# The order of the matmuls inside an attention step, with Pool's sums and the matrix Z in buffers of their own

## The chip, the cores and the metric

The kernel runs on one core of a Trainium2 chip. The metric is the device time of one launch in microseconds. Before the change the median of three runs is 3412.9 us (3410.66 to 3431.38).

## What is computed

The input x has shape (8, 1024, 256): 8 batches of 1024 tokens. With xn the layer norm of x, the output is x + attention A(xn) + attention B(xn).

```python
# attention A: 8 heads, latent projections of width 32
c_q, c_kv = h_t @ W_DQ + b_DQ, h_t @ W_DKV + b_DKV
q = concat(c_q @ W_UQ + b_UQ, c_q @ W_QR + b_QR)      # per head
k = concat(c_kv @ W_UK + b_UK, h_t @ W_KR + b_KR)
attn = softmax(q @ k.T / sqrt(160)); o = attn @ (c_kv @ W_UV + b_UV)
out_A = o @ W_O + b_O
# attention B: 16 heads of width 16; pos is a mask of the tokens from a cosine
# similarity; the 5 first tokens are in both classes
x_pos, x_neg = attention over pos keys, attention over ~pos keys
tok_out = where(pos, x_pos, x_neg); reg_out = (x_pos + x_neg)[:5] * 0.5
out_B = concat(reg_out, tok_out) @ W_proj + b_proj
```

## The kernel before

Constants, layer norm, masks and the first operands are made in a prologue; then comes the loop over batches. A batch has 96 **steps**: 32 steps A (`STEPS_A`, four groups of eight) and 64 steps B (`STEPS_B`, eight groups of eight). A group is four heads and 512 queries, and a step takes one chunk of 128 keys of it. All arithmetic is fp32 or fp32r.

In a step TensorE (PE) issues, in the order of its one queue:

- the **scores** (`scores`, L1089 for A, L1092 for B): two pairs, each of two 512-column matmuls into one of the PSUM tiles `Sg[0]` and `Sg[1]`. ScalarE (ACT) takes each pair's exponential (L862). The scores of a pair wait for the exponential of the same pair one step earlier (`e_done`). In A a matmul contracts over 114 rows and so needs the full height of the array. In B it contracts over 52 rows, and the two of a pair lie in rows 0 to 63 (e=0) and 64 to 127 (e=1).
- the **values** (`values`, L1104) of the step before: four matmuls, each into 32 output rows of bank `O`.
- the **denominators** (`denominators`, L1118), in A alone and in every second step: Pool adds the probabilities of two steps (`add_pair`, L746) into the place of the first, and four matmuls with ones go into bank M[2].
- four **maxima** ("ma" L1002, contracting over 98 rows, or "mb" L1008, over 50 rows with e alternating 0, 1, 0, 1). They are scores for a later group, with a 512-column result in a bank `M`; VectorE (DVE) reduces each to its row maximum (L1310) and by that frees the bank. I call them u0 to u3 in the order in which a step has them. In A groups 0 and 1 they are ma, in A groups 2 and 3 and B groups 0 to 5 mb, and in B groups 6 and 7 ma (none there in the last batch).
- at most steps one or no **job**: "fa" (a fold: one transpose of the negated maxima, read by two small DVE operations L1318 and L1320), "vb", "va", "lat", "kt0", "kb", "kt1", "qk0" to "qk3" (projections for later stages), "po" (output projection), "rs", "rt", "rv" (the 5 first tokens).

Maxima and jobs take the banks `M[i]` in rotation: M[0] and M[1] while the denominators own M[2], all three from B step 3 on (`THREE`). `index` works the rotation out at build time; PE waits on `m_free[bank]` before it writes a bank again. So with three banks the fourth use waits for the first one's reader, and with two banks the third does.

The order is written out by hand. Each step has three lists of jobs, filled by `place` (maxima) and `jobs_a`, `jobs_b` (jobs). PE walks scores 0, list 0, scores 1, list 1, values, denominators, list 2. That gives these step orders before the change:

- A, ma: S0 u0 S1 u1 (job) u2 V (D) u3
- A, mb: S0 S1 (job) u0 u1 V (D) u2 u3
- B, mb: S0 u0 u1 S1 V u2 u3 (job)
- B, ma: S0 S1 u0 u1 V u2 u3 (job)

ACT also copies some jobs' results to `stg` (`fills`, L899), in the order of its queue, and waits there for the store of the `stg` contents before (`st_out`). Pool splits them (`do_split`) and the SP queue stores them (`store_fill`) and loads them back. The SP queue walks a fixed list by groups: `dens` (denominators out and back), `shift` (folded maxima into an operand row), loads, stores, `recs`.

Of the kernel before, what the change touches and what calls it, by code (L numbers as in the profile page):

```python
# [4 lines left out]
F32 = mybir.dt.float32  # L5
# [8 lines left out]
P = 128  # L14
NC = S // P
# [21 lines left out]
STEPS = STEPS_A + STEPS_B  # L37
FILLS = ("cq", "kt0", "kb", "kt1", "qk0", "qk1", "qk2", "qk3")
# [27 lines left out]
def place(s, at, kind, nxt):  # L66

    units = max_units(kind, nxt)
    for i in range(NC):
        step, (u0, u1, u2, u3) = s[at + i], units[4 * i:4 * i + 4]  # L70
        if kind == "b" and len(s) == STEPS_B:
            step[0] += [u0, u1]
            step[2] = [u2, u3] + step[2]
        elif kind == "a" and len(s) == STEPS_A:
            step[0] += [u0]
            step[1] = [u1] + step[1] + [u2]
            step[2] = step[2] + [u3]
        else:
            step[1] += [u0, u1]
            step[2] = [u2, u3] + step[2]  # L80


def jobs_b(more):


    s = [[[], [], []] for _ in range(STEPS_B)]
    for g in range(GB):
        if g + 1 < GB:
            s[g * NC + 1][2].append(("fa", "b", g + 1))
        elif more:  # L90
            s[g * NC + 1][2].append(("fa", "a", 0))
    s[6][2] += [("rs", 0), ("rs", 1)]
    s[10][2] += [("rt", 0), ("rt", 1)]
    s[13][2] += [("rv", 0)]
    for c, at in enumerate((45, 47, 53, 55)):
        s[at][2].append(("po", c))
    if more:
        s[14][2] += [("lat", 0), ("lat", 1)]
        s[18][2] += [("va", 0)]
        for at, name in ((20, "kt0"), (24, "kb"), (28, "kt1"), (34, "qk0"), (42, "qk1"), (50, "qk2"), (58, "qk3")):  # L100
            s[at][2].append((name, 0))
            s[at + 1][2].append((name, 1))
    for g in range(GB):
        if g + 2 < GB:
            place(s, g * NC, "b", g + 2)
        elif more:
            place(s, g * NC, "a", g + 2 - GB)
    return s


def jobs_a(first):

    s = [[[], [], []] for _ in range(STEPS_A)]
    for g in range(GA):
        s[g * NC + 1][1].append(("fa", "a", g + 1) if g + 1 < GA else ("fa", "b", 0))
    if first:
        for at, name in ((2, "qk0"), (5, "qk1"), (10, "qk2"), (13, "qk3")):
            s[at][1].append((name, 0))
            s[at + 1][1].append((name, 1))
    for c, at in enumerate((3, 4, 6, 8, 18, 20, 22, 26)):  # L120
        s[at][1].append(("vb", c))
    if not first:
        for c, at in enumerate((12, 13, 14, 15)):
            s[at][1].append(("po", 4 + c))
    for g in range(GA):
        if g + 2 < GA:
            place(s, g * NC, "a", g + 2)
        else:
            place(s, g * NC, "b", g + 2 - GA)
    return s  # L130
# [26 lines left out]
THREE = 3  # L157
# [64 lines left out]
def program(nc, ctx, io, out):  # L222
# [33 lines left out]
    with nc.sbuf_tensor("Z", [P, 2 * S], F32R) as z_:  # L256
        Z = z_
    PTx = sb("PTx", [P, 2, 4, HALF])
    VB = sb("VB", [P, NC, HB // 2, 3 * DB])
# [42 lines left out]
    Zb = Z[:, 0:2 * QB_ * 144].rearrange("p (i c) -> p i c", c=144)  # L302
# [40 lines left out]
    def probs(kind, k):  # L343

        if kind == "a":
            return (PT if k % 4 < 2 else PTx)[:, k % 2]
        return PT[:, k % 2]
# [54 lines left out]
    z_clear = sem("z_clear")  # L402
# [32 lines left out]
    def _(sp):  # L435
# [144 lines left out]
        def load_z(b):  # L580
# [3 lines left out]
            wait_apart(sp, z_clear, b + 1)  # L584
# [23 lines left out]
        def a_steps(n, b, before):  # L608
            for g in range(GA):
                if before and g == 0:  # L610
                    load_residual(b, 1)
                if g:
                    dens(n, "a", g - 1)
                elif before:
                    dens(b, "b", GB - 1)
                kind, nxt = ("a", g + 1) if g + 1 < GA else ("b", 0)
                shift(n, kind, nxt, a_spot(n, b, ("fa", kind, nxt)))
# [22 lines left out]
        def b_steps(b, last):  # L640
            n = b + 1
            for g in range(GB):
                if g:
                    dens(b, "b", g - 1)
                else:
                    dens(b, "a", GA - 1)
                if g + 1 < GB:
                    shift(b, "b", g + 1, b_spot(b, last, ("fa", "b", g + 1)))
                elif not last:
                    shift(n, "a", 0, b_spot(b, last, ("fa", "a", 0)))  # L650
# [45 lines left out]
    def _(pool):  # L696
        fills = [(ident[:, :], 0.0), (ones32[:, :], 1.0), (VB[:, :, :, :], 1.0), (latT[96:97, :], 1.0),
                 (one_row[:, :], 1.0), (zero[:, :], 0.0), (QA[96:P, :].bitcast(F32), 1.0), (KA[96:P].bitcast(F32), 0.0)]
# [37 lines left out]
        def clear_z(b):  # L736
            wait_apart(pool, dn_done, b * PAIRS + PAIRS)
            nc.gpsimd.memset(Z[:, 0:2 * QB_ * 144].bitcast(F32), 0.0).then_inc(z_clear, 1)

        def add_pair(n, i):  # L740

            k = 2 * i + 1
            wait_apart(pool, pv_done, n * STEPS + k)
            wait_apart(pool, e_done, n * (2 * STEPS) + (2 * k + 2))
            to = probs("a", k - 1)
            nc.gpsimd.tensor_tensor(to, to, probs("a", k), ALU.add).then_inc(summed, 1)  # L746
# [42 lines left out]
        def b_steps(b, last):  # L789
            n = b + 1  # L790
            clear_z(b)
# [27 lines left out]
    def _(act):  # L819
# [25 lines left out]
        def exps(n, k, kind):  # L845

            step = n * STEPS + k
            later = n > 0
            of_a = k if kind == "a" else k - STEPS_A
            if kind == "a" and of_a >= 4:  # L850

                act.wait_ge(pv_done, step - 3)
                act.wait_ge(summed, n * PAIRS + (of_a - 4) // 2 + 1)
                if of_a % 2 == 0:
                    act.wait_ge(dn_done, n * PAIRS + ((of_a - 4) // 2 + 1))
            elif kind == "b" and of_a < 2:
                act.wait_ge(dn_done, n * PAIRS + (PAIRS - 1))
            elif kind == "b" or (later and of_a < 2):
                act.wait_ge(pv_done, n * STEPS + (k - 1))
            for pair in range(2):  # L860
                act.wait_ge(s_full, n * (2 * STEPS) + (2 * k + pair + 1))
                nc.scalar.activation(probs(kind, of_a)[:, 2 * pair:2 * pair + 2, :],  # L862
                                     Sg[pair][:, :].rearrange("p (j s) -> p j s", j=2), ACT.Exp,
                                     scale=SCALE_A if kind == "a" else SCALE_B).then_inc(e_done, 1)
# [37 lines left out]
        def a_steps(n, b, before):  # L902
            slots = JOBS_A if before else JOBS_A0
            for k in range(STEPS_A):
                exps(n, k, "a")
                if k == 0 and before:
                    take_out(b, "b", GB - 1)
                if k and k % NC == 0:
                    take_out(n, "a", k // NC - 1)
                if k > NC and k % NC == 1:  # L910
                    take_dens(n, k // NC - 1)
                fills(sum(slots[k], []), lambda j: a_spot(n, b, j), n)

        def b_steps(b, last):
            slots = JOBS_LAST if last else JOBS_B
            for k in range(STEPS_B):
                exps(b, STEPS_A + k, "b")
                if k == 0:
                    take_out(b, "a", GA - 1)
                elif k % NC == 0:  # L920
                    take_out(b, "b", k // NC - 1)
                if k == 1:
                    take_dens(b, GA - 1)
                if k == 8:
                    act.wait_ge(sr_ready, b + 1)
                    nc.scalar.activation(SR[:, :], SR[:, :], ACT.Exp, bias=rmx[:, 1:2], scale=SCALE_B
                                         ).then_inc(pr_ready, 1)
                fills(sum(slots[k], []), lambda j: b_spot(b, last, j), b + 1)
# [10 lines left out]
    def _(pe):  # L939
# [134 lines left out]
        def scores(n, k, kind, pair):  # L1074
# [11 lines left out]
            for e in range(2):  # L1086
# [8 lines left out]
        def values(n, k, kind):  # L1095
# [6 lines left out]
            for jj in range(4):  # L1102
                lhs = VA[:, c, :] if kind == "a" else of_v(c, 4 * q + jj)
                last = mm(O[32 * jj:32 * jj + 32, :], lhs, probs(kind, k)[:, jj, :], start=(c == 0), stop=(c == NC - 1),  # L1104
# [3 lines left out]
        def denominators(n, b, i):  # L1108
# [8 lines left out]
            for jj in range(4):  # L1117
                last = mm(DN[32 * jj:32 * jj + 32, :], ones32[:, :], probs("a", 2 * i)[:, jj, :],  # L1118
# [11 lines left out]
        def a_steps(n, b, before):  # L1130
# [6 lines left out]
            for k in range(STEPS_A):  # L1137
                scores(n, k, "a", 0)
                some(k, 0)
                scores(n, k, "a", 1)  # L1140
                some(k, 1)
                if k:
                    values(n, k - 1, "a")
                elif before:
                    values(b, STEPS_B - 1, "b")
                if k >= 3 and k % 2 == 1:
                    denominators(n, b, (k - 3) // 2)
                some(k, 2)

        def b_steps(b, last):  # L1150
# [7 lines left out]
            for k in range(STEPS_B):  # L1158
                scores(b, k, "b", 0)
                some(k, 0)  # L1160
                scores(b, k, "b", 1)
                some(k, 1)
                if k:
                    values(b, k - 1, "b")
                else:
                    values(b, STEPS_A - 1, "a")
                if k == 1:
                    denominators(b, b, PAIRS - 1)
                some(k, 2)
# [6 lines left out]
        values(B - 1, STEPS_B - 1, "b")  # L1176
# [4 lines left out]
    def _(dve):  # L1181
# [203 lines left out]
        def a_steps(n, b, before):  # L1385
            slots = JOBS_A if before else JOBS_A0
            for k in range(STEPS_A):
                for j in (j for part in slots[k] for j in part):
                    job(j, a_spot(n, b, j), b if j[0] == "po" else n, b)
                if k % NC == NC - 1:  # L1390
                    if k >= NC:
# [79 lines left out]
```

## Time and profile before

| | |
|---|---|
| median of 3 runs | 3412.9 us |
| span of the profiled execution | 3409.3 us |
| PE / DVE / ACT / POOL busy | 90% / 66% / 50% / 31% |
| chain that ended last | PE 75%, DVE 16% |
| maxima's reductions (DVE, L1310) | 3072 x 683 ns |
| one batch | 383.3 us (first copy of `O` in A at 1157.89 and, three batches on, at 2307.85) |

The span runs from the first to the last instruction; the page gives no other time for that execution, and the lowest of the three runs is 1.4 us above it. In an answer of the timeline each row is a run of instructions of one line: its start, its length from the first start to the last end, and the count. What tells how long a thing holds PE is the difference of two starts, since the matmuls overlap.

### The profile page before, as it was taken

What the parts mean: (1) busy time and instruction counts of PE and PEld (TensorE: products, weight loads), DVE (VectorE), ACT (ScalarE), POOL (GpSimd) and SP (SyncE); (2) the same over time, 40 slices, a digit from 0 to 9 for tenths busy, and PEclk for the clock granted to TensorE, in tenths of its full rate; (3) what the DMA queues carried; (4) which work ended last, traced back from release to release, by engine and by line L of the source; (5) the groups of instructions that cost most, each with busy time, mean ns of one, the idle gap of its engine ahead of it and who ended that gap; (6) DMA issues with size and microseconds to landing.
All of it is one profiled execution on the core that took longest, in us unless ns stands there. A gap on an engine that the chain in (4) does not pass through costs nothing.

```text
span 3409.3 us, 47004 instructions
## 1 busy us (share of the span) xinstructions
PE 3051.9 (90%) x17538; PEld 1327.5 (39%) x17538; DVE 2265.2 (66%) x4088; ACT 1709.1 (50%) x1948; POOL 1060.2 (31%) x552
## 2 busy tenths in 40 slices
PE   5538898999989998999989998999989999899997
PEld 4423433344333433344333433344333433344333
DVE  4435466776767667776767667776767667676782
ACT  1211354654555454654555454654555455654565
POOL 1021451235222451235222451235222451235201
PEclk8765999999999999999999999999989999999998
DMA  3212421450034201450034301450034201550001
GB/s 116 89 49 69 95 52 41 106 107 17 28 83 99 60 22 47 106 104 18 28 83 97 62 19 50 105 105 18 28 83 96 64 18 37 117 107 15 19 15 33
DMA packets 130051, 213.54 MB, mean 63 GB/s; under 512 B 48376, under 2 KB 76952, under 8 KB 129688
## 3 DMA queue, kind: packets, MB, share of 16 engines
q1 hardware_dynamic: 125480, 202.24, 24.9%
q10 hardware_dynamic: 4352, 8.39, 0.7%
q8 instruction: 136, 2.23, 0.3%
q14 instruction: 83, 0.68, 0.1%
HBM read 137.28 MB, written 73.02 MB: 62 GB/s over the span
## 4 chain that ended last, share of the span: by engine, by line
PE 75%; DVE 16%; issue 3%; DMA 3%; POOL 2%; ACT 1%; SPq 0%; DVEq 0%; POOLq 0%; ACTq 0%
PE O L1104 22%; PE M L1008 14%; DVE mx L1310 13%; PE M L1002 8%; PE S L1092 7%; PE S L1089 4%; PE M L1028 3%; PE M L1118 3%; PE M L1069 2%; PE M L974 2%; PE M L1037 2%; PE M L1071 2%; PE M L1024 1%; DMA kt_d<-stg 1%; PE M L1033 1%
## 5 line engine op out<-in xcount | busy, mean ns | idle before, releaser
L1310 DVE TENSOR_REDUCE mx<-M 128x1 f32<-128x512 f32 x3072 | 1975.6, 683 | 742.0 <-PE M L1008 443.8
L862 ACT ACTIVATE PT<-S 128x1024 f32<-128x1024 f32 x1280 | 1269.1, 1023 | 881.7 <-PE S L1092 572.9
L1008 PE MATMUL M<-KB,QB 50*128 50x512 f32 x2048 | 684.2, 488 | 129.4 <-DVE mx L1310 75.9
L1008 PEld LDWEIGHTS M<-KB,QB 50*128 50x128 f32 x2048 | 281.2, 189 | 796.2 <-issue 395.6
L1104 PE MATMUL O<-PT,VB 128*32 128x512 f32 x4096 | 562.9, 622 | 0.7 <-ACT PT L862 0.7
L1092 PE MATMUL S<-QB,KB 52*128 52x512 f32 x2048 | 527.1, 448 | 2.4 <-ACT PT L862 2.1
L1002 PE MATMUL M<-KA,QA 98*128 98x512 f32 x1024 | 449.8, 479 | 38.8 <-DVE mx L1310 15.5
L746 POOL TENSOR_TENSOR PT<-PT 128x2048 f32<-128x2048 f32 x64 | 292.2, 4566 | 381.9 <-PE O L1104 364.7
L862 ACT ACTIVATE PTx<-S 128x1024 f32<-128x1024 f32 x256 | 248.5, 1022 | 249.0 <-PE S L1089 248.9
L746 POOL TENSOR_TENSOR PTx<-PTx 128x2048 f32<-128x2048 f32 x64 | 292.2, 4566 | 228.8 <-PE O L1104 228.8
L1002 PEld LDWEIGHTS M<-KA,QA 98*128 98x128 f32 x1024 | 182.8, 195 | 352.6 <-issue 193.4
L1089 PE MATMUL S<-QA,KA 114*128 114x512 f32 x1024 | 316.1, 410 | 0.0
L1092 PEld LDWEIGHTS S<-QB,KB 52*128 52x128 f32 x2048 | 222.2, 191 | 150.5 <-issue 121.7
L899 ACT ACTIVATE stg<-M 128x512 f32<-128x512 f32 (+1 forms) x112 | 66.6, 597 | 313.5 <-PE M L1028 132.5
L1089 PEld LDWEIGHTS S<-QA,KA 114*128 114x128 f32 x1024 | 185.4, 190 | 58.9 <-issue 29.3
L731 POOL CAST stg<-stg 128x512 fp32r<-128x512 f32 (+1 forms) x112 | 68.3, 610 | 307.0 <-ACT stg L899 306.7
L764 POOL TENSOR_TENSOR OS<-OS,RB 128x512 f32<-128x512 f32 x32 | 41.0, 1281 | 384.0 <-DMA RB<-recb_d 384.0
L770 POOL TENSOR_TENSOR OB<-OB,RB 128x512 f32<-128x512 f32 x32 | 41.0, 1281 | 371.2 <-DMA RB<-recb_d 354.2
L1104 PEld LDWEIGHTS O<-PT,VB 128*32 128x32 f32 x4096 | 81.4, 109 | 190.3 <-issue 113.7
L733 POOL TENSOR_TENSOR stg<-stg 128x512 fp32r<-128x512 f32 (+1 forms) x112 | 143.1, 1278 | 8.9
L1104 PE MATMUL O<-PT,VA 128*32 128x512 f32 x1024 | 136.4, 605 | 0.0
L1104 PE MATMUL O<-PTx,VA 128*32 128x512 f32 x1024 | 136.4, 605 | 0.0
(146 smaller groups left out, 1940.0 us busy)
## 6 DMA issues: line engine op xcount, KB each, us to landing
qk_d<-stg SPq DMA_DIRECT2D x32, 1024.0 KB
KA<-kt_d SPq DMA_DIRECT2D x48, 512.0 KB, 7.3
QB<-qk_d SPq DMA_DIRECT2D x192, 128.0 KB
KB<-qk_d SPq DMA_DIRECT2D x192, 128.0 KB
kt_d<-stg SPq DMA_DIRECT2D x16, 1024.0 KB
RB<-recb_d SPq DMA_DIRECT2D x64, 256.0 KB
PT<-in_x SPq DMA_DIRECT2D x16, 512.0 KB, 3.8
xn_d<-xnT ACTq DMA_DIRECT2D x16, 512.0 KB, 2.8
```

What stands on the lines that cost most here:

```text
L731: nc.gpsimd.tensor_copy(stg[0:rows, 0, cols].bitcast(F32R), src).then_inc(pool_chain, 1)
L733: nc.gpsimd.tensor_tensor(stg[0:rows, 1, cols].bitcast(F32R), src, stg[0:rows, 0, cols], ALU.subtract).then_inc(split, 1)
L746: nc.gpsimd.tensor_tensor(to, to, probs("a", k), ALU.add).then_inc(summed, 1)
L862: nc.scalar.activation(probs(kind, of_a)[:, 2 * pair:2 * pair + 2, :], Sg[pair][:, :].rearrange("p (j s) -> p j s", j=2), ACT.Exp, scale=S ...
L1002: done = mm(m[:, :], QA[0:A_MAX_ROWS, at:at + P], KA[0:A_MAX_ROWS, 4 * q + 2 * a + e, keys], start=True, stop=True)
L1008: done = mm(m[:, :], QB[rows, 2 * q + a, at:at + P], KB[rows, 2 * q + a, keys], start=True, stop=True)
L1028: done = mm(m[:, :], Wqkv[:, k, P * q:P * q + P], xnT[:, k, hf * HALF:(hf + 1) * HALF], start=(k == 0), stop=(k == KD - 1))
L1089: last = mm(to, KA[0:A_ROWS, 4 * q + 2 * pair + e, ks], QA[0:A_ROWS, qs], start=True, stop=True)
L1092: last = mm(to, KB[rows, 2 * q + pair, ks], QB[rows, 2 * q + pair, qs], start=True, stop=True)
L1104: last = mm(O[32 * jj:32 * jj + 32, :], lhs, probs(kind, k)[:, jj, :], start=(c == 0), stop=(c == NC - 1), skip_group_check=True)
L1118: last = mm(DN[32 * jj:32 * jj + 32, :], ones32[:, :], probs("a", 2 * i)[:, jj, :], start=(c == 0), stop=(c == 3), skip_group_check=True)
L1310: v.tensor_reduce(mx[:, g % 2, unit, kh:kh + 1], m[:, :], AX.X, ALU.max).then_inc(free, 1)
```

## The change

The step has one order in all stages: u0 u1, scores 0, u2, scores 1, u3, job, values, denominators. In the second pair of scores e runs 1, 0 instead of 0, 1. Lists of jobs are now indexed by blocks of `RUN` = 1 steps, with four lists each. Some jobs move by one step or two. Pool's sums go to a tile `SUM`, and B uses both probability tiles, PT and PTx. Z has its own buffer, cleared once in the prologue and not in every batch. The SP queue does `shift` ahead of `dens`. The third bank is used from B step 2 on.

```diff
+RUN = 1
+SPREAD = ((0, 2), (2, 3), (3, 4))
+MID = 2
 def place(s, at, kind, nxt):
     units = max_units(kind, nxt)
-    for i in range(NC):
-        step, (u0, u1, u2, u3) = s[at + i], units[4 * i:4 * i + 4]
-        if kind == "b" and len(s) == STEPS_B:
-            step[0] += [u0, u1]
-            step[2] = [u2, u3] + step[2]
-        elif kind == "a" and len(s) == STEPS_A:
-            step[0] += [u0]
-            step[1] = [u1] + step[1] + [u2]
-            step[2] = step[2] + [u3]
-        else:
-            step[1] += [u0, u1]
-            step[2] = [u2, u3] + step[2]
+    for i in range(NC // RUN):
+        u = units[4 * RUN * i:4 * RUN * (i + 1)]
+        for part, (lo, hi) in enumerate(SPREAD):
+            s[at + i][part] = u[lo:hi] + s[at + i][part]
...
-    s[13][2] += [("rv", 0)]
-    for c, at in enumerate((45, 47, 53, 55)):
+    s[12 // RUN][MID] += [("rv", 0)]
+    for c, at in enumerate((44, 46, 52, 54)):
...
-        for at, name in ((20, "kt0"), (24, "kb"), (28, "kt1"), (34, "qk0"), (42, "qk1"), (50, "qk2"), (58, "qk3")):
-            s[at][2].append((name, 0))
-            s[at + 1][2].append((name, 1))
+        for at, name in ((20, "kt0"), (24, "kb"), (28, "kt1"), (34, "qk0"), (40, "qk1"), (48, "qk2"), (58, "qk3")):
+            s[at // RUN][MID].append((name, 0))
+            s[(at + 2) // RUN][MID].append((name, 1))
...
-    for c, at in enumerate((3, 4, 6, 8, 18, 20, 22, 26)):
+    for c, at in enumerate((2, 4, 6, 10, 18, 20, 22, 26)):
...
-THREE = 3
+THREE = 2 // RUN
...
+    SUM = sb("SUM", [P, 4, HALF])
+    Z = sb("Z", [P, 2 * QB_ * 144], F32R)
...
-    def probs(kind, k):
-        if kind == "a":
-            return (PT if k % 4 < 2 else PTx)[:, k % 2]
-        return PT[:, k % 2]
+    def probs(k):
+        return (PT if k % 4 < 2 else PTx)[:, k % 2]
...
             for g in range(GB):      # SP queue; the same in A
+                shift(...)
                 dens(...)
-                shift(...)
...
         def add_pair(n, i):
-            wait_apart(pool, pv_done, n * STEPS + k)
+            if n or i:
+                wait_apart(pool, dn_done, n * PAIRS + i)
...
-            for e in range(2):
+            for e in ((0, 1), (1, 0))[pair]:
...
-            for k in range(STEPS_B):             # PE; A is the same
-                scores(b, k, "b", 0)
-                some(k, 0)
-                scores(b, k, "b", 1)
-                some(k, 1)
-                values(b, k - 1, "b")
-                some(k, 2)
+            for d in range(BLOCKS_B):
+                for i in range(2 * RUN):
+                    some(d, i)
+                    scores(b, RUN * d + i // 2, "b", i % 2)
+                for i in range(RUN):
+                    some(d, 2 * RUN + i)
+                    values(b, RUN * (d - 1) + i, "b")
+                some(d, PARTS - 1)
```

## Rows read from the trace of the kernel before

**Rows 1.** The page: the span, and busy time of each engine with its share.

```profile
span 3409.3 us, 47004 instructions
PE 3051.9 (90%) x17538; PEld 1327.5 (39%) x17538; DVE 2265.2 (66%) x4088; ACT 1709.1 (50%) x1948; POOL 1060.2 (31%) x552
```

**Rows 2.** Busy times of engines in one stretch: B group 4, eight steps.

```profile
1389.50:1416.22 26.72, 24.91 (x139) 8.80 (x141) 20.82 (x37) 17.76 (x20) 4.93 (x5) 1.00 0.40 109
```

**Rows 3.** Groups of instructions: busy us, mean ns | idle before, and its releasers.

```profile
L1310 DVE TENSOR_REDUCE mx<-M 128x1 f32<-128x512 f32 x3072 | 1975.6, 683 | 742.0 <-PE M L1008 443.8 <-PE M L1002 286.1
L862 ACT ACTIVATE PT<-S 128x1024 f32<-128x1024 f32 x1280 | 1269.1, 1023 | 881.7 <-PE S L1092 572.9 <-PE S L1089 303.7
...
L1320 DVE TENSOR_TENSOR sh<-M,sh 16x128 fp32r<-16x128 f32 x96 | 26.7, 278 | 3.3
L1318 DVE CAST sh<-M 16x128 fp32r<-16x128 f32 x96 | 26.0, 271 | 7.6 <-PE M L1012 6.9
```

**Rows 4.** Timeline of PE: start us, length us; B step with mb, no job.

```profile
1277.83 1.06 PE L1104 MATMUL O<-PT,VB 128*32 128x512 f32 x8
1278.83 0.50 PE L1008 MATMUL M<-KB,QB 50*128 50x512 f32 x2
1279.17 0.39 PE L1092 MATMUL S<-QB,KB 52*128 52x512 f32 x2
1279.40 0.39 PE L1008 MATMUL M<-KB,QB 50*128 50x512 f32 x1
1280.11 0.50 PE L1008 MATMUL M<-KB,QB 50*128 50x512 f32 x1 [0.32 <-DVE mx L1310]
...
1280.77 0.64 PE L1104 MATMUL O<-PT,VB 128*32 128x512 f32 x4
```

**Rows 5.** Timeline of DVE in the same step.

```profile
1279.37 1.89 DVE L1310 TENSOR_REDUCE mx<-M 128x1 f32<-128x512 f32 x3 [0.45 <-PE M L1008]
```

**Rows 6.** Timeline of PE: A step with mb and denominators, no job.

```profile
1213.63 0.50 PE L1008 MATMUL M<-KB,QB 50*128 50x512 f32 x2
1214.07 1.21 PE L1089 MATMUL S<-QA,KA 114*128 114x512 f32 x4
1215.21 0.81 PE L1008 MATMUL M<-KB,QB 50*128 50x512 f32 x2
1215.95 1.07 PE L1104 MATMUL O<-PT,VA 128*32 128x512 f32 x8
1216.83 1.04 PE L1118 MATMUL M<-PTx,ones 128*32 128x512 f32 x8
1217.80 0.50 PE L1008 MATMUL M<-KB,QB 50*128 50x512 f32 x2
```

**Rows 7.** Timeline of PE: A step with ma and denominators, no job.

```profile
1140.75 0.64 PE L1089 MATMUL S<-QA,KA 114*128 114x512 f32 x2
1141.22 0.40 PE L1002 MATMUL M<-KA,QA 98*128 98x512 f32 x1
1141.46 0.63 PE L1089 MATMUL S<-QA,KA 114*128 114x512 f32 x2
1141.92 0.98 PE L1002 MATMUL M<-KA,QA 98*128 98x512 f32 x2
1142.84 1.06 PE L1104 MATMUL O<-PT,VA 128*32 128x512 f32 x8
```

**Rows 8.** Timeline of PE: B step with ma, no job.

```profile
1109.26 1.07 PE L1104 MATMUL O<-PT,VB 128*32 128x512 f32 x8
1110.26 0.73 PE L1002 MATMUL M<-KA,QA 98*128 98x512 f32 x2
1110.92 0.73 PE L1092 MATMUL S<-QB,KB 52*128 52x512 f32 x4
1111.59 0.73 PE L1002 MATMUL M<-KA,QA 98*128 98x512 f32 x2
1112.25 0.64 PE L1104 MATMUL O<-PT,VB 128*32 128x512 f32 x4
```

**Rows 9.** Timeline of ACT behind B step 24: the copy of fill kb.

```profile
1363.35 0.59 ACT L899 ACTIVATE stg<-M 8x512 f32<-8x512 f32 x1 [7.26 <-DMA kt_d<-stg]
```

## What I expect of it

> **What bounds the kernel now.** The page comes first: PE is busy 90% of the span, DVE 66%, ACT 50% [rows 1]. A busy PE here isn't one at its peak, so I went to single steps: the time from one start to the next is what a thing holds PE for. The groups show that DVE idles for want of maxima (742 us before L1310) and ACT for want of scores (882 us before L862) [rows 3]: PE's queue sets the time. The question is then how long PE needs for one step in each of four stages, and where it waits inside it.
>
> **Shape of the array.** Where matmuls of one shape follow each other, each holds PE for 0.235 us: S-S-u is 0.47 us for two and u-S 0.24 us in an A step, all of full height [rows 7]; in a B step a half-height pair, both halves at once, holds it for 0.23 us (1279.17 to 1279.40) [rows 4]. Where the shape changes it is dearer. A pair alone between the denominators' 32 columns and full-height scores takes 0.43 us (1213.63 to 1214.07), the four scores after it 1.14 us, which is 0.20 us over 4 x 0.235 [rows 6]. In the B step with ma, two full-height maxima take 0.66 us and two pairs of scores 0.67 us, each 0.20 us over 2 x 0.235 [rows 8]. So a run of n (matmuls or pairs) of one shape takes 0.235n + 0.20 us: 0.10 before its first, 0.10 behind its last. The Trainium skill says in TensorEngine Tiling (Array Packing), Key Properties, that a change of the tiling mode drains TensorE, while a change of tile alone doesn't; the trace agrees, with the 0.20 us.
>
> **Life of a bank.** From a maximum's start to its reduction's it takes 0.54 us (1278.83 to 1279.37), from there to the next write of the same bank 0.74 us (1280.11) [rows 4, 5]. Reductions follow each other at 0.605 us ((1.89 - 0.68) / 2, taking 0.683 as the last one's length) [rows 3, 5]. So a bank can be written again 1.28 us after its maximum started, the one after it at the earliest at 1.14 + 0.745 = 1.885 us. That is PE's wait in the B step of now: u1 stands 0.32 us idle for DVE [rows 4], because it is the fourth use of three banks after u2.
>
> **The change, stage by stage.** T = 0 is the start of u0; values alone hold PE for 1.00 us [rows 4]. A job's own streaming is the same before and after and cancels.
>
> *B, mb (48 steps).* Shapes don't change inside u0 u1 S0 u2 S1 u3; with e reversed in the second pair, u2 runs beside one half of S1. u0/u1 at 0, S0 0.335, u2 0.57, the other half of S1 0.805. u3 is the fourth use again and waits until 1.28; alone it takes 0.43, values 1.00: a step of 2.71 us. Now it is 2.94 (1277.83 to 1280.77) [rows 4]. Gain 0.22 us x 25 plain steps = -5.5 us. With a fold (6 steps) it is now 2.94 + 0.27 + 0.28 + some 0.05 of hand-over = 3.54, since the two DVE operations stand between reductions [rows 3]; the eight steps of group 4 then leave (26.72 - 5 x 2.94 - 3.54) / 2 = 4.24 us for each of its two qk steps [rows 2]. After it the fold is the fifth use, waits until 1.885, takes 0.21 at the least (no row has it in this place; up to 0.33) and the step is some 3.15: -0.39 x 6 = -2.3 us. Job steps lose. Now the job lies behind u2 u3, with its bank free, and DVE reduces under it: a qk step has 1.00 + 0.43 + 0.905 (three pairs) = 2.34 us besides the job, so the job holds 1.90 us. After it the job has to wait behind u3 for the bank of u1, until 1.885, and values follow: 1.885 + 1.90 + 1.00 = 4.79, +0.55 us. For qk and po that is 6 x 0.55, for kt and kb (6 steps, whose remainder is some 0.14 larger now) 6 x 0.41, for rs, rt, rv, lat and va together +2.2 (each +0.5; the long reduction behind rs comes under more work, -0.3): +8.0 us. Sum of the stage: +0.2 us, nothing.
>
> *A, ma (16 steps).* All of full height; two banks. Now the wait is at u2 behind u1, later it is at u2 behind S0: u0 0, S0 0.34 and 0.57, u2 1.28 (0.24 late), S1, u3 2.09, values 2.42, end 3.42. Now it is as long: from S0 at 1140.75 to values at 1142.84 it takes 2.09, u3 0.34 ahead of S0 and values 1.00, 3.43 in all, with the same 0.24 + 0.1 of wait before u2 [rows 7]. Plain steps: 0. The eight jobs (vb, po) are the third use after u2, wait 0.24 and start unhidden: +0.32 each = +2.6; the two folds gain 0.25 each. +2.1 us.
>
> *A, mb (16 steps).* The old step has three runs: u2 u3 as a pair, four scores, u0 u1, then values: 1213.63 to 1216.83 + the denominators, 4.17 us, or 3.31 without the latter's 0.86 [rows 6]. The new one has five: u0 u1 0.43, S0 0.67 (to 1.10), u2 starts at 1.28 by its bank, 0.43, S1 0.67, u3 0.43, values 1.00 = 3.81 us. +0.50 us x 10 plain steps; vb steps +0.44 x 4, since the old wait for vb's copy goes away; the folds 0. +6.8 us. Nothing covers it: PE is the queue everybody waits for.
>
> *B, ma (16 steps in 7 batches).* Old: u2 u3, four scores as two pairs, u0 u1, values: 2.99 us (1109.26 to 1112.25), with no wait in it [rows 8]. New: u0 u1 0.67, then S0, u2, S1, u3 alone, 0.43 each, values 1.00 = 3.40 us. By then u3's bank is long free (1.97 against 1.28). +0.42 x 16 = +6.7 us.
>
> *Queues.* The copy of kb stands 7.26 us for the store of kt0 and blocks ACT and, through its bank, PE [rows 9]; the positions of that chain are the same, so it stays. Between kb's second half and kt1 there are now two steps for three. SP's `shift`, moved ahead of `dens`, now waits for a fold one step after the group's start, with `dens` and the store of kb queued behind it. I count +0.9 us in 7 batches for it (from 0 to 3). Denominators then reach the reciprocal some 5 us later, with more than 15 us in hand. Four probability buffers in B, SUM, and Z cleared once take away waits on which nobody's wait ends now: ACT's idle time before its exponentials is ended by PE's scores (572.9 and 303.7 of 881.7 us [rows 3]), so 0. The third bank's first use moves to B step 2, where it meets ACT's copy of the denominators (0 to 1 us a batch; I take 0.1).
>
> Sum: 8 x (0.2 + 2.1 + 6.8 + 0.1) + 7 x (6.7 + 0.9) = 74 + 53 = **+127 us**. The sum is of differences inside the profiled execution, whose span of 3409.3 us lies 1.4 us below the lowest run and 3.6 below the median; on the median it gives 3540 us.
>
> **Bounds.** The one thing no row shows is a single half-height matmul or a single pair between two full-height ones. At the least it costs what staying in shape costs (0.235, then five runs are no dearer than three), at the most a further 0.10 on either side. I take 0.43, the pair between denominators and scores being of the same two changes. At the lower end for one side of each, A mb and B ma fall from 101 us to about 55: 3494 us. The pairing of u2 with half of S1 behind a changed e may fail: 0.235 x 48 x 8 is 90 us at most, but u3's wait for its bank hides all of it up to 0.24 a step; so 0 to 10.
>
> **Rivals.**
>
> 1. *The change of shape costs only what it costs now* (not slower). Three single runs in a row would be hidden by PE's look-ahead: weights of the next shape loaded while the present one streams. For it: weight loads are hidden wherever the shape stays [rows 7]. Against it: rows 6 and 8 show the full price at each of their changes, without exception. Then A mb and B ma fall to 0, and 8 x 2.4 + 6 = +25, less if jobs find their banks: about 3435, within 1%. It decides if a single maximum in A takes under 0.3 us.
>
> 2. *DVE paces the B steps* (faster). If u3 found its bank ready, mb steps would fall to 4 x 0.605 = 2.42 us, the job steps would lose nothing, and with rival 1's cheap changes 31 plain and fold steps x -0.52 x 8 = -129, and +17 from A's jobs: 3300 us. Against it: with three banks u3's 1.28 us is arithmetic [rows 4, 5]. The Trainium skill's Perfetto Trace Analysis, Matmuls, wants independent groups to rotate through banks so that evacuation overlaps; the rotation here is the same before and after, and only its fourth use matters.
>
> 3. *The SP chain turns into a wait* (slower yet). Shorter gaps from kb to kt1 and from qk0 to qk1 (4 steps for 7) leave ACT standing for stores, as once now for 7.26 us [rows 9]. At 3 to 5 us more a batch: 3570 us.
>
> **Chances.** My forecast, 3540 us, 0.66 (its own range 3490 to 3570); rival 1 0.13; rival 2 0.08; rival 3 0.10; 0.03 for the rest. The range that holds 8 in 10 runs from half-priced changes with gains in the job steps, 3455, to rival 3's 3585. About 1% (34 us) is what a measurement of this kernel tells from no change: slower 0.78, the same 0.12, faster 0.10.
>
> **What would show it.** In the changed kernel: A steps with mb of 3.8 us without and 4.65 with denominators; B steps with ma of 3.4 us; plain B steps with mb of 2.7 us, with one idle stretch of PE before the last maximum that DVE ends; qk steps of 4.8 us; DVE's idle time grown, not fallen. It would be wrong if a single maximum between scores took 0.24 us in place of 0.43, or if u3 were not the one that waits.

## The result and the profile after

The changed kernel takes 3494.83 us (median of 4 runs, 3493.57 to 3498.47), the kernel before 3414.15 us beside it. The ratio is 1.023, with an interval of 1.0204 to 1.0257: slower, by some 80 us where I had forecast 127. The page of the changed kernel, which answers to [rows 1] and the first two of [rows 3]:

```profile
span 3493.8 us, 46889 instructions
PE 3164.2 (91%) x17538; PEld 1350.6 (39%) x17538; DVE 2268.3 (65%) x4088; ACT 1706.9 (49%) x1948; POOL 1049.9 (30%) x545
...
L1303 DVE TENSOR_REDUCE mx<-M 128x1 f32<-128x512 f32 x3072 | 1965.4, 684 | 815.0 <-PE M L998 503.5
```

The instructions of PE are the same in number. PE is busy 112 us longer, DVE's work is unchanged, and it idles 73 us longer before its reductions. PE still sets the time, and needs longer for the same matmuls.

The timeline of PE in a plain B step with mb of the changed kernel (L1094 is values, L998 maxima mb, L1082 scores), which answers to [rows 4]. Values and denominators are four matmuls each in the kernel and leave eight records in the trace:

```profile
1303.22 1.06 PE L1094 MATMUL O<-PTx,VB 128*32 128x512 f32 x8
1304.22 0.50 PE L998 MATMUL M<-KB,QB 50*128 50x512 f32 x2
1304.55 0.40 PE L1082 MATMUL S<-QB,KB 52*128 52x512 f32 x2
1304.79 0.39 PE L998 MATMUL M<-KB,QB 50*128 50x512 f32 x1
1304.79 0.61 PE L1082 MATMUL S<-QB,KB 52*128 52x512 f32 x2
1305.49 0.49 PE L998 MATMUL M<-KB,QB 50*128 50x512 f32 x1
1305.91 0.64 PE L1094 MATMUL O<-PTx,VB 128*32 128x512 f32 x4
```

2.69 us from values to values, for 2.94 before. u3 starts 1.27 us after u0 (1304.22 to 1305.49), though the last of the scores before it started at 1305.02: that is the bank's life of 1.28 us. u2 starts together with one half of scores 1.

A plain A step with mb, which answers to [rows 6] (L1079 is scores of A):

```profile
1249.98 1.06 PE L1094 MATMUL O<-PT,VA 128*32 128x512 f32 x8
1250.98 0.50 PE L998 MATMUL M<-KB,QB 50*128 50x512 f32 x2
1251.41 0.73 PE L1079 MATMUL S<-QA,KA 114*128 114x512 f32 x2
1252.26 0.50 PE L998 MATMUL M<-KB,QB 50*128 50x512 f32 x1
1252.69 0.72 PE L1079 MATMUL S<-QA,KA 114*128 114x512 f32 x2
1253.34 0.49 PE L998 MATMUL M<-KB,QB 50*128 50x512 f32 x1
1253.76 1.06 PE L1094 MATMUL O<-PTx,VA 128*32 128x512 f32 x8
```

3.78 us for 3.31. Each of u2 and u3 alone holds PE for 0.42 to 0.43 us. The trace shows a part of what a change of shape costs: the weight load (PEld) of the first score behind u2 starts together with its matmul at 1252.69, that of the second at 1252.80, 0.23 us ahead of its matmul. And a plain B step with ma, which answers to [rows 8] (L992 is maxima ma):

```profile
1507.54 1.06 PE L1094 MATMUL O<-PTx,VB 128*32 128x512 f32 x8
1508.54 0.73 PE L992 MATMUL M<-KA,QA 98*128 98x512 f32 x2
1509.20 0.50 PE L1082 MATMUL S<-QB,KB 52*128 52x512 f32 x2
1509.63 0.50 PE L992 MATMUL M<-KA,QA 98*128 98x512 f32 x1
1510.06 0.49 PE L1082 MATMUL S<-QB,KB 52*128 52x512 f32 x2
1510.48 0.50 PE L992 MATMUL M<-KA,QA 98*128 98x512 f32 x1
1510.92 0.64 PE L1094 MATMUL O<-PTx,VB 128*32 128x512 f32 x4
```

3.38 us for 2.99, every run of one shape between two others 0.42 to 0.44 us. A qk step of the changed kernel, the first of group 4:

```profile
1422.75 1.06 PE L1094 MATMUL O<-PT,VB 128*32 128x512 f32 x8
1423.74 0.50 PE L998 MATMUL M<-KB,QB 50*128 50x512 f32 x2
...
1425.03 0.49 PE L998 MATMUL M<-KB,QB 50*128 50x512 f32 x1
1425.62 1.98 PE L1018 MATMUL M<-xnT,Wqkv 128*128 128x512 f32 x4
1427.54 0.64 PE L1094 MATMUL O<-PT,VB 128*32 128x512 f32 x4
```

The job starts 1.88 us after u0, 0.59 after u3, which alone would be 0.43: it waits for the bank of u1. From values to values (1422.75 to 1427.54) the step takes 4.79 us.

ACT copies `O` out at the end of each group, and I count a batch from its first such copy to the next batch's. By these, the six batches between the first and the last are 11.4 to 16.4 us longer than before, 13.6 in the mean; the first is 8.8 us longer and the last 4.0 us *shorter*. With -1.7 for the time before and -0.2 after them that is the 84.5 us between the spans.

### The profile page after: what moved, and what is told of

Same layout as the page of the kernel before. It is cut to its first block, busy times and chain, and to the rows that moved or that the text cites. A ratio compares the mean times of both kernels' runs of the same rounds, so it can differ in the third digit from the quotient of the medians.

```text
span 3493.8 us, 46889 instructions
## 1 busy us (share of the span) xinstructions
PE 3164.2 (91%) x17538; PEld 1350.6 (39%) x17538; DVE 2268.3 (65%) x4088; ACT 1706.9 (49%) x1948; POOL 1049.9 (30%) x545
## 4 chain that ended last, share of the span: by engine, by line
PE 68%; DVE 21%; DMA 4%; issue 3%; ACT 2%; POOL 1%; SPq 0%; DVEq 0%; ACTq 0%; POOLq 0%
PE O L1094 20%; DVE mx L1303 19%; PE M L998 12%; PE M L992 8%; PE S L1082 4%; PE M L1018 3%; PE S L1079 3%; PE M L1108 3%; PE M L1059 2%; PE M L1027 2%; PE M L964 2%; PE M L1061 2%; DMA kt_d<-stg 1%; PE M L1023 1%; ACT PT L844 1%
## 5 line engine op out<-in xcount | busy, mean ns | idle before, releaser
L844 ACT ACTIVATE PTx<-S 128x1024 f32<-128x1024 f32 x768 | 755.9, 1023 | 742.5 <-PE S L1082 409.3
L844 ACT ACTIVATE PT<-S 128x1024 f32<-128x1024 f32 x768 | 757.6, 1023 | 611.5 <-PE S L1079 319.1
L998 PE MATMUL M<-KB,QB 50*128 50x512 f32 x2048 | 748.9, 494 | 104.7 <-ACT stg L881 46.4
L998 PEld LDWEIGHTS M<-KB,QB 50*128 50x128 f32 x2048 | 294.1, 190 | 852.7 <-DVE mx L1303 451.9
L1082 PE MATMUL S<-QB,KB 52*128 52x512 f32 x2048 | 486.2, 435 | 2.5 <-ACT PT L844 1.6
L992 PE MATMUL M<-KA,QA 98*128 98x512 f32 x1024 | 448.3, 482 | 28.9 <-DMA KA<-kb_d 7.7
L738 POOL TENSOR_TENSOR SUM<-PT 128x2048 f32<-128x2048 f32 x64 | 291.5, 4555 | 391.8 <-PE M L1108 227.4
L738 POOL TENSOR_TENSOR SUM<-PTx 128x2048 f32<-128x2048 f32 x64 | 291.7, 4558 | 279.2 <-PE M L1108 279.2
L1079 PE MATMUL S<-QA,KA 114*128 114x512 f32 x1024 | 350.6, 423 | 0.0
L992 PEld LDWEIGHTS M<-KA,QA 98*128 98x128 f32 x1024 | 180.3, 194 | 374.3 <-issue 238.1
L1082 PEld LDWEIGHTS S<-QB,KB 52*128 52x128 f32 x2048 | 269.9, 194 | 101.9 <-issue 71.8
L1094 PE MATMUL O<-PT,VB 128*32 128x512 f32 x2048 | 297.1, 640 | 0.0
L1094 PE MATMUL O<-PTx,VB 128*32 128x512 f32 x2048 | 290.8, 625 | 1.2 <-ACT PTx L844 0.7
L1079 PEld LDWEIGHTS S<-QA,KA 114*128 114x128 f32 x1024 | 174.3, 190 | 80.1 <-issue 62.6
L1094 PE MATMUL O<-PTx,VA 128*32 128x512 f32 x1024 | 136.8, 606 | 0.0
L1094 PE MATMUL O<-PT,VA 128*32 128x512 f32 x1024 | 136.4, 605 | 0.0
```

The lines of the kernel that those rows point to most:

```text
L738: nc.gpsimd.tensor_tensor(SUM[:, :, :], probs(k - 1), probs(k), ALU.add).then_inc(summed, 1)
L844: nc.scalar.activation(probs(k)[:, 2 * pair:2 * pair + 2, :], Sg[pair][:, :].rearrange("p (j s) -> p j s", j=2), ACT.Exp, scale=SCALE_A if ...
L992: done = mm(m[:, :], QA[0:A_MAX_ROWS, at:at + P], KA[0:A_MAX_ROWS, 4 * q + 2 * a + e, keys], start=True, stop=True)
L998: done = mm(m[:, :], QB[rows, 2 * q + a, at:at + P], KB[rows, 2 * q + a, keys], start=True, stop=True)
L1079: last = mm(to, KA[0:A_ROWS, 4 * q + 2 * pair + e, ks], QA[0:A_ROWS, qs], start=True, stop=True)
L1082: last = mm(to, KB[rows, 2 * q + pair, ks], QB[rows, 2 * q + pair, qs], start=True, stop=True)
```

## Experiments

All but e6 and e7 compute the same as the kernel before; these two compute wrong maxima and scale the exponentials down by 10,000, so their output is not the attention. The kernel before stood at 3418 to 3421 us beside these runs, 4 to 7 us above the 3414 beside the changed kernel, so a difference of a few us between an experiment and the changed kernel says nothing. Traces are of one run each, and that run can lie off its kernel's median. Where an order is put back, it is put back in the changed kernel's lists (shortened; `step` is the step's number):

```diff
+        how = order_of(stage, kind, jobs, step)
+        if how == "new":  step[:] = [[u0, u1], [u2], [u3] + jobs, []]
+        elif how == "aa": step[:] = [[], [u0], [u1] + jobs + [u2], [u3]]
+        elif how == "ab": step[:] = [[], [], jobs + [u0, u1], [u2, u3]]
+        elif how == "bb": step[:] = [[], [u0, u1], [], [u2, u3] + jobs]
+        elif how == "ba": step[:] = [[], [], [u0, u1], [u2, u3] + jobs]
```

**e6: one shape in the A steps.** The edit, shortened:

```diff
-    mm(m, QB[rows, 2 * q + a, at:at + P], KB[rows, 2 * q + a, keys])
+    mm(m, QA[0:98, at:at + P], KA[0:98, 4 * (q % 2) + 2 * a + e, keys])   # groups 0, 1 of B
```

> The changed kernel, its order untouched, but the half-height maxima of B groups 0 and 1, which stand in the 16 A steps, are computed from QA and KA over 98 rows, full height like the scores around them; the exponentials' scale is 10,000 times smaller so that nothing overflows. So the output is not the attention. Theory (what those steps lost is changes of shape, not the order itself): the step falls from 3.79 to the 3.41 us of A steps with ma, 8 x 16 x 0.38 = 49 us: 3446 us. Rival (the order's loss is in bank waits): no change, 3490 to 3500 us, or slower by the pair that is now two matmuls.

Measured: 3450.98 us (3448.53 to 3451.71), 44 us below the changed kernel. The timeline of PE in a plain A step (L1016 maxima, L1100 scores, L1115 values):

```profile
1236.03 0.74 PE L1016 MATMUL M<-KA,QA 98*128 98x512 f32 x2
1236.61 0.63 PE L1100 MATMUL S<-QA,KA 114*128 114x512 f32 x2
1237.31 0.50 PE L1016 MATMUL M<-KA,QA 98*128 98x512 f32 x1
1237.65 0.63 PE L1100 MATMUL S<-QA,KA 114*128 114x512 f32 x2
```

The same queue order, with maxima that are twice as high and no longer run as a pair, is faster: from u0 to scores 1 it takes 1.62 us in place of 1.71, and u2 starts at the bank's 1.28 in both. The plain A step takes 3.42 us for 3.79 and the A steps of a batch 141.4 us for 146.5; 8 x 5.1 = 41 is all but 3 of the 44 us. What was lost is the change of shape and not the order as such.

**e7: a shorter life of the bank.**

```diff
-    v.tensor_reduce(mx[...], m[:, :], AX.X, ALU.max)
+    v.tensor_reduce(mx[...], m[:, 0:HALF // 2], AX.X, ALU.max)
```

> The changed kernel, but each reduction of a maximum reads 256 of its 512 columns (output not the attention; scale of the exponentials as in e6_one_shape). VectorE then needs some 0.42 us for 0.68. Theory (u3 and the jobs behind it wait for banks): plain B steps with mb fall from 2.70 to 2.44 us, qk steps from 4.79 to some 4.35, A steps by 0.2 to 0.35 us: about 3300 us. Rival (TensorE's own work is what ends the step): above 3450 us.

Measured: 3284.09 us (3275.65 to 3285.46), 211 us below the changed kernel, though PE has the same work. Its timeline of PE (L1015 maxima, L1099 scores, L1111 values):

```profile
1345.26 0.50 PE L1015 MATMUL M<-KB,QB 50*128 50x512 f32 x2
1345.59 0.40 PE L1099 MATMUL S<-QB,KB 52*128 52x512 f32 x2
1345.83 0.40 PE L1015 MATMUL M<-KB,QB 50*128 50x512 f32 x1
1345.83 0.63 PE L1099 MATMUL S<-QB,KB 52*128 52x512 f32 x2
1346.27 0.50 PE L1015 MATMUL M<-KB,QB 50*128 50x512 f32 x1
1346.70 1.07 PE L1111 MATMUL O<-PTx,VB 128*32 128x512 f32 x8
1347.70 0.50 PE L1015 MATMUL M<-KB,QB 50*128 50x512 f32 x2
```

u3 comes 1.01 us after u0 for 1.27, and the step takes 2.44 us: 1.28 - 0.27, as said. A qk step takes 4.35 us for 4.79, as said too, while plain B steps with ma, in which the sum has no wait for a bank, stay at 3.37 us. The second term of the sum, the bank's life, is shown.

**e4: scores 1 with e forward.**

```diff
-            for e in ((0, 1), (1, 0))[pair]:
+            for e in range(2):
```

> The changed kernel with e running 0, 1 in both pairs of scores. u2 then finds its half of the array wanted by the next score matmul and shares PE with none. Theory (u3's wait for its bank ends the step, so there is slack before it): 0 to +10 us, 3495 to 3505. Rival (the pairing earns its 0.235 us in each of 48 steps): +90 us, 3585.

Measured: 3496.94 us (3493.30 to 3501.83), +2 us, within noise. u3 still comes 1.28 us after u0, so there is slack enough before it, and the pairing of u2 earns nothing that could be measured.

**e3: old order in B steps with ma.** `return "ba" if (stage, kind) == ("b", "a") else "new"`

> The changed kernel with the old order in the 16 B steps of a batch whose maxima are ma, alone. Theory (two more changes of shape on either side of u2 and u3): from 3.37 to 2.99 us a step, 7 x 16 x 0.38 = 43 us: 3452 us. Rival (only the fold and job steps gain): above 3480 us.

Measured: 3464.07 us (3463.23 to 3465.15), 31 us less, of the 43 expected. In the trace the 16 steps are 6.5 us a batch shorter. But the last B step now ends with u2 u3 and the first A step begins with u0 u1: four maxima in a row, on two banks, where PE waits. That edge takes back 1.6 us a batch.

**e2: old order in A steps with mb.** `return "ab" if (stage, kind) == ("a", "b") else "new"`

> The changed kernel with the old order in the 16 A steps of a batch whose maxima are mb, alone. Theory (five runs of a shape for three, two half-height maxima alone): the step goes from 3.79 to 3.31 us, 8 x 16 x 0.42 to 0.48, so 54 to 60 us come back: 3435 to 3441 us. Rival (these steps are hidden behind something else): 3480 us or more.

Measured: 3482.11 us (3473.88 to 3482.84): only 12.7 us less. That is the rival's number, but not for the rival's reason: the plain steps did fall to 3.30 us. But here is the edge from A to B, in the timeline of PE (L1015 maxima, L1099 scores of B, L1111 values, L1125 denominators), and behind it the busy times of PE, PEld, DVE, ACT and POOL, with the granted clock after them (1.00 is 2.4 GHz, 0.50 is 1.2 GHz):

```profile
879.98 1.06 PE L1111 MATMUL O<-PTx,VA 128*32 128x512 f32 x8
880.86 1.04 PE L1125 MATMUL M<-SUM,ones 128*32 128x512 f32 x8
881.83 0.50 PE L1015 MATMUL M<-KB,QB 50*128 50x512 f32 x2
883.11 1.09 PE L1015 MATMUL M<-KB,QB 50*128 50x512 f32 x2 [0.78 <-DVE mx L1320]
...
885.98 1.08 PE L1111 MATMUL O<-PTx,VA 128*32 128x512 f32 x4
```

```profile
870.00:880.00 10.00, 10.00 (x56) 4.54 (x52) 6.84 (x12) 4.93 (x7) 6.45 (x2) 1.00 0.00 0
880.00:890.00 10.00, 8.55 (x41) 3.04 (x41) 6.55 (x12) 4.47 (x6) 4.53 (x1) 0.73 0.08 26
890.00:900.00 10.00, 9.47 (x53) 2.99 (x50) 6.03 (x11) 5.15 (x7) 0.00 (x0) 0.76 0.05 9
```

u0 starts 1.28 us behind u2, and PE is idle for 0.78 of it; the step takes 6.00 us for 4.16 in the changed kernel. Then PE runs for 7 to 10 us at 1.2 GHz, in seven of the eight batches. In the 40 us before, it had run at 2.4 GHz and was busy 9.8 to 10.0 us of every 10.

**e12: the same, with that edge mended.** `"ab"` in these A steps and `"bb"` in B steps 0 and 1.

> As e2_undo_a_mb, but B steps 0 and 1 have the old order as well, so that u2 u3 of the last A step are not followed at once by u0 u1 (four maxima on two banks; in e2 that step took 6.0 us and behind it TensorE was granted half its clock for 10.2 us in each of seven batches). Theory (the loss of those steps is the shape changes, and e2 lost it again at this edge): 3494.8 - 54 to 60 + 3 = 3438 to 3444 us, and the half-clock stretch at that edge is gone. Rival (undoing the order gives little in itself, whatever the edge): 3475 us or more.

Measured: 3460.53 us (3447.61 to 3470.66), 34 us less than the changed kernel, between the theory's 3438 to 3444 and the rival's 3475. (The traced run lies 10 us over the median.) The A steps of a batch now take 139.7 us for 146.5 (by starts of values, mean of the last seven batches), 6.8 less, which is the sum's term for them, 8 x 6.8 = 54. The half-clock stretch at the edge is gone in seven of eight batches. But the B steps take back 3.5 us a batch in the mean: 1.6 at the edge, the rest in B groups 0 to 3, where it goes from 1.1 us less in one batch to 5.6 more in another. From 345 us of the span to its end (I call that the loop) the trace has 247 us at half clock for 198 in the changed kernel.

**e1, e14, e10: is the order the whole loss?** e1: `return stage + kind`, the old order everywhere. e14: e1 with `dens` ahead of `shift` again. e10: e1 with the jobs at their old steps.

> The changed kernel with the four old orders of maxima, scores, jobs and values put back in its own lists; everything else of the change stays (new places of the jobs by one or two steps, SUM, Z in its own buffer, four probability buffers in B, shift ahead of dens, third bank from B step 2, e reversed in the second pair). Theory (the order inside the step is the whole loss): the time of the kernel before, 3405 to 3420 us. Rival (part of the loss is in the queues and the moved jobs): 3435 us or more. Rival (the rest is a gain that hid part of the loss, so that 127 became 80): 3365 to 3385 us.

Measured: 3449.48 us (3428.53 to 3473.11, ten runs), ratio to the kernel before 1.0088 (1.0057 to 1.0119): the first rival holds, that the order is not the whole loss. Some 45 us of the change's 80 go with the order (3494.8 - 3449.5), and something else costs some 29 (3449.5 - 3420.8, the kernel before beside it).

> As e1_old_order, with dens ahead of shift on the SP queue again, the jobs at their new steps. The other half of the question of e10. If the moved jobs cost the 1%: as e1, 20 to 30 us above the kernel before. If the SP queue does: the time of the kernel before.

Measured: 3449.16 us (3428.94 to 3462.98), ratio 1.0078 (1.0047 to 1.0108), as e1: within the intervals the SP queue's order costs nothing.

> As e1_old_order, with the jobs back at their old steps (rv at 13, po at 45, 47, 53, 55, the halves of kt, kb and qk in adjacent steps, qk1 at 42, qk2 at 50, vb at 3, 4, 6, 8); the queues and buffers stay changed. e1 stood about 1% above the kernel before, with TensorE at half its clock for 13.7 to 30.7 us at a time around the projections kt0 to kt1. Theory (the moved jobs do that): the time of the kernel before, within 8 us. Rival (SP's shift ahead of dens does it): as e1, 25 us or more above the kernel before.

Measured: 3425.62 us (3416.14 to 3458.95), ratio 1.0034 (1.0006 to 1.0061). By the medians the moved jobs are the larger part, and 7 us remain for queues and buffers; the intervals of e1, e14 and e10 touch, so the split isn't sharp. Where the loss lies shows in e1's busy times behind B step 24 (columns as in e2, and behind the clock the share and GB/s of the DMA), and ACT's row there, which answers to [rows 9]:

```profile
2510.00:2520.00 10.00, 4.66 (x24) 1.33 (x21) 5.34 (x10) 2.05 (x2) 1.49 (x3) 0.84 0.42 132
2520.00:2530.00 10.00, 7.77 (x27) 2.13 (x27) 2.95 (x6) 4.92 (x6) 3.12 (x3) 0.50 0.75 161
2530.00:2540.00 10.00, 10.00 (x36) 2.82 (x34) 5.06 (x8) 4.57 (x5) 1.86 (x2) 0.50 0.10 17
2540.00:2550.00 10.00, 10.00 (x37) 3.41 (x38) 5.31 (x9) 4.58 (x5) 1.88 (x2) 0.63 0.00 0
```

```profile
2521.11 0.59 ACT L898 ACTIVATE stg<-M 8x512 f32<-8x512 f32 x1 [8.61 <-DMA kt_d<-stg]
```

ACT stands for the store of kt0 and PE, which needs ACT's copy of `O`, with it. Half the clock is granted from 2516.8 on and kept for 30.7 us, though PE is busy without a gap from 2522.2 to their end. In the kernel before the same wait comes with 7 to 14 us of half clock, in e10 with 14 in each of the seven batches. The runs of one kernel go with this: e1's run at a mean granted clock of 0.937 took 3428.5 us, its run at 0.920 took 3473.1; the kernel before took 3409 us at 0.946 and 3437 at 0.937. (e1's trace is of a run 20 us *under* its median.)

**e5: jobs behind values in B steps with mb.** `"behind": step[:] = [[u0, u1], [u2], [u3], jobs]`

> The changed kernel, but in B steps with mb the jobs stand behind values and not ahead of them. Theory (a job ahead of values waits behind u3 for the bank of u1, 0.17 us, and needs two more changes of shape only where it already has them): a qk step takes 4.61 us for 4.79, 7 x 17 x 0.18 = 15 to 20 us less: 3477 us. Rival (what a job step loses against the old order is DVE standing idle under the job): more comes back, 4.24 us a step, 3440 us.

Measured: 3490.47 us (3487.27 to 3510.51), 4 us less, which is within noise and neither the theory's 3477 nor the rival's 3440. The qk steps take 4.62 us, as worked out, so the term is right: B groups 4 and 5 together fall from 59.0 to 57.7 us, 0.2 us for each of their six job steps. But group 0 rises from 29.2 to between 30.5 and 31.4 us, with a stretch of half clock in every batch that the changed kernel does not have there.

**e8: the new order where it pays.**

```diff
+    if (stage, kind) == ("b", "b") and k >= 2:
+        return "bb" if [j for j in jobs if j[0] != "fa"] else "new"
+    return stage + kind                       # and the jobs at their old steps
```

> The new order only where the theory says that it pays: in B steps with mb that hold no job or a fold, from B step 2 on; the old order everywhere else, and the jobs at their old steps. Theory: against the old order -0.24 us x 25 plain steps and -0.46 x 5 folds a batch, more in the last: 60 to 70 us below the kernel before, 3345 to 3360 us. Rival (half-clock stretches or the queues take it back): 3400 us or more.

Measured: 3412.27 us (3403.07 to 3419.28, ten runs), ratio to the kernel before 0.9973 (0.9956 to 0.9989): 0.3% under the kernel before, 8 us of the 60 to 70 hoped for. Its busy times in B groups 3, 4 and 5:

```profile
1370.86:1400.23 29.37, 28.05 (x131) 9.57 (x133) 19.38 (x34) 17.63 (x22) 7.68 (x9) 0.76 0.41 97
1400.23:1425.32 25.09, 24.53 (x139) 9.10 (x141) 20.74 (x37) 17.19 (x19) 4.94 (x5) 1.00 0.45 117
1425.32:1453.09 27.77, 27.56 (x152) 11.27 (x153) 20.93 (x38) 17.11 (x19) 6.31 (x6) 1.00 0.50 109
```

Group 4 takes 25.09 us for the 26.72 of [rows 2], group 5 27.8 for 29.7, groups 2 to 4 of the last batch 22.0 for 24.1 each. In the first seven batches groups 0 to 3 have half the clock for some 38 us a batch, for some 20 before (the loop 314 us in all, for 181). They take 4.1 us a batch more than before, where the steps should have gained.

**e13: the new order in groups 4 and 5 alone** (and 1 to 5 in the last batch). The other orders, the jobs' steps and the SP queue's order are old; the buffers stay changed.

> Old order, old job steps, old SP order, but in B groups 4 and 5 (in the last batch groups 1 to 5) plain steps and steps with a fold have the new order. In e8_best those two groups took 25.1 and 27.8 us for 26.7 and 29.7, while groups 0 to 3 lost to half-clock stretches what the steps gained. Theory: 3.5 us x 7 + 3.5 + some 8 in the last batch = 35 us below the kernel before: about 3385 us. Rival (the half clock follows into these groups too): no gain.

Measured: 3419.02 us (3413.54 to 3436.47, twelve runs), ratio 1.0008 (0.9991 to 1.0025): no gain. Groups 4 and 5 have theirs (25.1 and 27.8 us, clock 1.00); groups 0 to 3, which but for the SP queue are as in e10, took 5.4 us a batch more than in the kernel before (0.9 to 13.1), with 287 us of half clock in the loop. The traced run lies 17 us over the median of its kernel, so a part of that is the run and not the kernel. The rival was wrong on the place and right on the sum.

## Why the prediction was right in kind and too large in size

*Price of a change of shape (0.20 us a run):* right. 0.42 to 0.44 us for a run of one in every stage; e6 takes the changes away in this queue order, and the loss goes. The case that no row of before showed cost its upper bound. Rival 1 is out. The Trainium skill's rule on it (TensorEngine Tiling (Array Packing), Key Properties: a change of mode drains the engine) holds here, at 0.20 us a run.

*Life of a bank (1.28 us), u3 as the one that waits:* right. 2.69 us for 2.71, the qk step 4.79 for 4.79, e7 2.44 for 2.44. Rival 2 is out.

*A stages:* right. +8.4 us a batch against +8.9 (by starts of values, which keep the last step of A with A, +9.0).

*B ma:* right. +0.39 us in plain steps for +0.42, and e3 puts the 16 steps at 6.5 us a batch for 6.7.

*B mb:* plain 2.70 for 2.71, folds 3.08 for 3.15, kt 3.93 for 3.94. Of the one-off jobs, which I had put at +0.5 us each, rs (6.71 for 6.23 before) and va (6.56 for 6.02, where both had the full clock) came out so, and rt did not (4.06 for 4.12). The steps of rv and lat had half clock in many batches, lat 6.5 to 9.6 us for 6.7 to 8.1, and can't be set side by side. All of B is +5.2 us a batch for +7.9.

*Queues:* rival 3 is out. ACT's longest wait for kt0's store in the loop is 7.3 us for 7.7, for kb's 2.8 for 2.4; ACT waits for no store of qk behind the first batch. No run shows the +0.9 us a batch that I had put on the SP queue, and e14 finds no cost of its order.

**The step that failed is the sum's "8 x".** It counts the last batch as one like the others. That batch has no kt, kb, qk, lat and va, so B's losses of +8.0 us by jobs nearly vanish, and its 37 plain steps gain 0.24 us each: -4.0 us where the sum had +9.2. (Some 3 us of that are clock, by my estimate: the last batch had 10 us at half clock before and 3 after.) The first batch, whose qk jobs were moved apart, lost 8.8 us and not 16.8; its A group 1 takes 46.4 us with the jobs moved (e1) and 49.4 with them at their old steps (e10). These two make 21 of the 42 us that the profiled spans lie under the sum; six batches at 13.6 for 16.8 make 19, and they lie in the B mb stage with its queue terms, since the other three stages came out as summed.

That 3494.8 us is also the 3494 that I gave for changes of shape at a lower price is chance: they cost their full price, and what was missing lay elsewhere. And the result is at the lower edge of the forecast's own range (3490 to 3570).

What the sum lacked altogether is the clock. In the changed kernel the loop had 198 us at half clock for 181 before; 17 us more at half clock cost 8 us at most, by my estimate, so it hardly showed in the result. In e1, e2, e12, e8, e13 and e14 it did: 230 to 314 us. A step's gain or loss held where the clock held, and B groups 0 to 3 are where it didn't.

## What to carry to other kernels

Count an order of matmuls in runs of one array shape: where shapes alternate, spreading work evenly to spare a wait on a bank can cost more in changes of shape than the wait. Count the uses of the rotating banks between two long blocks too, since the one that comes after the last bank waits a full life of it, wherever it stands. And weigh a term by the steps that have it, first and last round apart, before multiplying by the rounds.

## What the runs showed of the hardware

- Two orders of the same work were granted different clocks. e2 has 0.78 us of idle PE at one edge, and behind it 7 to 10 us at 1.2 GHz in seven batches; with the edge mended (e12) the stretch is gone there in seven of eight batches, and others grow longer elsewhere.
- The stretch of half clock that holds the wait for kt0's store lasts from 7 us (kernel before) to 31 us (e1) or 51 us (e14, where it begins 29 us ahead of that wait, at the job va), and differs from one batch to the next of one execution. What decides its length stays open; no run here took the clock apart from the order.
- A half-height matmul alone cost as much as a full-height one, 0.43 us between other shapes; next to its own shape a pair of them cost 0.235 us.
